# A graph network's first attention pass: one tile in eight looked up by TensorE in place of a gather

## The diff under test

The last tile of each half is no longer gathered. Its source numbers are loaded, VectorE makes a one-hot of the lane, TensorE multiplies three bf16 pieces of the node rows by it into one PSUM bank in two parts (groups 0 to 3, then 4 to 6), VectorE masks the blocks out of PSUM, and TensorE folds them into the place of that tile in `xt`. A small matmul turns the tile back to rows, which ScalarE copies to `xs` for the store. The pieces are cut again after each layer. Masks, fold matmuls and semaphores of the earlier stages are reshaped to match, and one more barrier clears semaphores.

```diff
@@ earlier stages
+        def cut_pieces(dve, one_by_one):
+            left = h_sb
+            for q in range(3):
+                got = pieces[:, q, :].rearrange("p (t d) -> p t d", d=D)
+                one_by_one(dve, dve.tensor_copy(got, left[:, :, :]))
+                if q < 2:
+                    one_by_one(dve, dve.tensor_tensor(tmp[:, :, :], left[:, :, :], got, ALU.subtract))
+                    left = tmp
...
-                            done = pe.matmul(folded[:, 0:wide], fold[0:parts_of(g), :], masked[0:parts_of(g), g, :],
+                            done = pe.matmul(folded[:, 0:wide], fold[:, :], masked[:, g, :],
...
+            if stage == 0:
+                nc.all_engine_barrier()
+                for one in (idx_ready, lanes_ready, found_ready, masked_ready, folded_ready, turned_ready,
+                            rows_ready, rows_out, hot_ready, part_ready, part_added, *g_src_loaded):
+                    nc.sync.sem_clear(one)
+                nc.all_engine_barrier()
@@ first attention pass, SyncE
+                    def far_sources(j, h):
+                        for k in range(2):
+                            sp.dma_start(srcb[:, h, k, :], src_rows[k, bass.ds(j * CHUNKS + (h * HALF + CUT), 1), :
+                                                                    ].to_broadcast([P, P])).then_inc(src_loaded[h], 16)
...
+                    def keep_far(j, h):
+                        sp.wait_ge(s["far_out"], 2 * j + (h + 1))
+                        sp.dma_start(xs_dram[:, bass.ds((j * CHUNKS + (h * HALF + CUT)) * D, D)], xs[:, h, far_cols]
+                                     ).then_inc(far_stored[h], 16)
@@ GpSimd (CUT = HALF - 1)
-                            for u in range(HALF):
+                            for u in range(CUT):
@@ ScalarE
+                    def far_rows_out(j, h, first):
+                        act.wait_ge(s["far_ready"], 2 * j + (h + 1))
+                        if not first:
+                            act.wait_ge(far_stored[h], 16 * j)
+                        act.activation(xs[:, h, far_cols], found[:, 0:D], ACT.Copy).then_inc(s["far_out"], 1)
...
                             turned_out(j, h)
+                            far_rows_out(j, h, first)
@@ VectorE
+                    def mask(j, h):
+                        for g in range(GROUPS):
+                            if g % STRIPS == 0:
+                                dve.wait_ge(s["found_ready"], 4 * j + (2 * h + g // STRIPS + 1))
+                            at = P * (g % STRIPS)
+                            done = dve.scalar_tensor_tensor(
+                                masked[0:parts_of(g), g, :], srcb[0:parts_of(g), h, 1, :], block_of[0:parts_of(g), g:g + 1],
+                                found[0:parts_of(g), at:at + P], ALU.is_equal, ALU.mult)
+                            if g in (STRIPS - 1, GROUPS - 1):
+                                done.then_inc(s["masked_ready"], 1)
...
                     def round_(j, more):
+                        mask(j, 0)
                         spread(j, 1)
+                        lanes_of(j, 1)
                         leaky(j, 0)
+                        mask(j, 1)
...
                             spread(j + 1, 0)
+                            lanes_of(j + 1, 0)
                         leaky(j, 1)
@@ TensorE
+                    def find(j, h, part, first=False):
+                        if part:
+                            pe.wait_ge(s["masked_ready"], 4 * j + (2 * h + 2))
+                        else:
+                            pe.wait_ge(s["lanes_ready"], 2 * j + (h + 1))
+                            if not first:
+                                pe.wait_ge(s["far_out"], 2 * j + h)
+                        for g in range(STRIPS * part, min(STRIPS * part + STRIPS, GROUPS)):
+                            at = P * (g % STRIPS)
+                            for q in range(3):
+                                last = pe.matmul(found[0:parts_of(g), at:at + P], pieces[:, q, P * g:P * g + parts_of(g)],
+                                                 lane_hot[:, h, :], start=(q == 0), stop=(q == 2))
+                        last.then_inc(s["found_ready"], 1)
+
+                    def fold_blocks(j, h):
+                        pe.wait_ge(s["masked_ready"], 4 * j + (2 * h + 3))
+                        for g in range(GROUPS):
+                            last = pe.matmul(xt[far_rows, h, far_at], fold[:, :], masked[:, g, :],
+                                             start=(g == 0), stop=(g == GROUPS - 1))
                         last.then_inc(s["xt_ready"], 1)
 
+                    def turn_back(j, h):
+                        pe.wait_ge(s["xt_out"], 2 * j + (h + 3))
+                        pe.matmul(found[:, 0:D], xz[far_rows, far_at], ident[far_rows, far_rows], start=True, stop=True
+                                  ).then_inc(s["far_ready"], 1)
...
-                        turn(j, 0)
-                        score(j - 1, 1)
-                        project(j, 0)
-                        turn(j, 1)
-                        score(j, 0)
-                        project(j, 1)
+                    def half(j, h, before, after):
+                        turn(j, h)
+                        find(j, h, 1)
+                        if before is not None:
+                            score(*before)
+                        fold_blocks(j, h)
+                        turn_back(j, h)
+                        project(j, h)
+                        if after is not None:
+                            find(*after, 0)
```

More of the change, by code:

```diff
@@ L119, in build @@
         fold = sb(top, "fold", [P, D])
+        pieces = sb(top, "pieces", [NP5, 3, NT5 * D], BF16)
         loads = Count(sem("constant_loads"))
@@ L130, in link, with parts_of @@
             eng.wait_ge(chain.sem, chain.by(instruction))
+        def cut_pieces(dve, one_by_one):
[6 more added lines that the diff above has]
+                    left = tmp
+        def parts_of(g):
+            return D * min(STRIPS, NT5 - STRIPS * g)
         def layer_norm(dve, act_steps, scale=None):
@@ L671, in build @@
         sums = sb(rec_stack, "sums", [D, 2, WIN])
-        pieces = sb(rec_stack, "pieces", [NP5, 3, NT5 * D], BF16)
         def window_starts(eng, bases, j, h):
@@ L717, in _ @@
                     if stage != 0:
[L718 to L724, removed]
+                        cut_pieces(dve, link)
                 @block.scalar
@@ L1096, in _ @@
                     half(TPC - 1, 1, None)
+        idx_ready = sem("g_idx_ready")
+        lanes_ready = sem("g_lanes_ready")
+        found_ready = sem("g_found_ready")
+        masked_ready = sem("g_masked_ready")
+        folded_ready = sem("g_folded_ready")
+        turned_ready = sem("g_turned_ready")
+        rows_ready = sem("g_rows_ready")
+        rows_out = sem("g_rows_out")
+        hot_ready = sem("g_hot_ready")
+        part_ready = sem("g_part_ready")
+        part_added = sem("g_part_added")
+        g_src_loaded = [sem(f"g_src_loaded{h}") for h in range(2)]
         def gather_and_aggregate(stage):
@@ L1113, in gather_and_aggregate @@
                 rows = ps(st, f"rows{stage}", [P, 512])
-                idx_ready = sem(f"idx_ready{stage}")
-                src_loaded = [sem(f"src_loaded{stage}{h}") for h in range(2)]
                 gathered = [sem(f"gathered{stage}{h}") for h in range(2)]
[L1117 to L1126, removed]
                 def next_half(j, h):
                     return (j, 1) if h == 0 else (j + 1, 0)
-                def parts_of(g):
-                    return D * min(STRIPS, NT5 - STRIPS * g)
                 @block.sync
@@ L1141, in load @@
                                              "(o t) e -> o (t e)", o=1).to_broadcast([P, wide])
-                                         ).then_inc(src_loaded[h], 16)
+                                         ).then_inc(g_src_loaded[h], 16)
                     for h in range(2):
@@ L1261, in _ @@
                     link(dve, dve.memset(sums[:, :, :], 0.0))
+                    link(dve, dve.memset(masked[:, GROUPS - 1, :], 0.0))
                     dve.sem_inc(part_added, 8)
@@ L1279, in lanes_of @@
                     def lanes_of(j, h):
-                        dve.wait_ge(src_loaded[h], 32 * j + 32)
+                        dve.wait_ge(g_src_loaded[h], 32 * j + 32)
                         dve.tensor_scalar(lane_hot[:, h, :], srcb[0:NP5, h, 0, :], lanes[0:NP5, 0:1], None, ALU.is_equal
@@ L1410, in build @@
                  "part_ready", "part_added", "products", "stored", "att_zeroed", "y_ready", "colsum", "peaked", "lowered", "raised",
-                 "summed", "logged", "ends_in", "ends_out", "cleared")
+                 "summed", "logged", "ends_in", "ends_out", "cleared",
+                 "lanes_ready", "found_ready", "masked_ready", "far_ready", "far_out")
         s = {n: sem("l_" + n) for n in names}
@@ L1415, in build @@
         xs_stored = [sem(f"l_xs_stored{h}") for h in range(2)]
```

(64 more changed lines are left out.)

## The program it belongs to

```python
def _gatv2(x, src, dst, Wl, Wr, att, bias):          # x: 3125x32, 8 heads of 32
    xl = (x @ Wl).reshape(-1, H, C)
    xr = (x @ Wr).reshape(-1, H, C)
    e = leaky_relu(xl[src] + xr[dst], 0.2)
    logits = einsum('ehc,hc->eh', e, att)
    m = segment_max(logits, dst)
    p = exp(logits - m[dst])
    alpha = p / segment_sum(p, dst)[dst]
    out = segment_sum(alpha[:, :, None] * xl[src], dst)
    return out.mean(axis=1) + bias
# three times: x = bn(leaky_relu(gatv2(x)) + x); the third without the leaky_relu
```

## Where the time went without the edit

| | value |
|---|---|
| profiled execution | 10688.55 us, span 10686.7 us |
| granted TensorE clock, mean | 0.764 |
| PE busy | 7578.6 us (71%) |
| DVE busy | 7037.2 us (66%) |
| POOL busy | 7058.2 us (66%) |
| ACT busy | 2352.4 us (22%) |
| L1496, gathers of the first pass | 2448, 2369.1 us busy |

### One profiled run, no edit

One profiled execution on the slowest core, in us unless ns is written; L12 is line 12 of the kernel. 1 busy time (PEld: TensorE's weight loads), 2 busy tenths in 40 slices (PEclk: granted clock), 3 DMA queues, 4 the chain that ended last, 5 costly groups with the idle time before them and its releaser, 6 DMA issues. The chain is left out here.

```text
span 10686.7 us, 219506 instructions
## 1 busy us (share of the span) xinstructions
PE 7578.6 (71%) x59621; PEld 5573.7 (52%) x59621; DVE 7037.2 (66%) x17925; ACT 2352.4 (22%) x6625; POOL 7058.2 (66%) x7472
## 2 busy tenths in 40 slices
PE   1677775999899995699945554875555685555487
PEld 1677775666444443466633333773333574333377
DVE  9899996777799996777733336863333883333686
ACT  0111111001122220001112222422222342222242
POOL 0677775677566660077747775977777795777597
PEclk9755555999555557799967777987777897777798
DMA  0110111111222221011123331003333002333100
GB/s 6 10 11 10 10 10 44 29 29 29 56 73 74 72 64 52 5 29 28 27 66 89 89 87 41 27 21 92 89 89 79 20 26 55 89 87 89 44 26 21
DMA packets 892203, 506.00 MB, mean 47 GB/s; under 512 B 601959, under 2 KB 837537, under 8 KB 891136
## 3 DMA queue, kind: packets, MB, share of 16 engines
q1 hardware_dynamic: 714658, 421.91, 14.2%
q0 software_dynamic: 170336, 83.53, 5.3%
q10 hardware_dynamic: 7166, 0.08, 0.2%
HBM read 437.13 MB, written 66.85 MB: 47 GB/s over the span
## 5 line engine op out<-in xcount | busy, mean ns | idle before, releaser
L1496 POOL DMA_INDIRECT xs<-node_table,idx x2448 | 2369.1, 968 | 1072.9 <-issue 776.5
L1158 POOL DMA_INDIRECT xs<-node_table,idx x1224 | 1237.4, 1011 | 1009.5 <-ACT idx L1168 603.9
L1558 DVE SCALAR_TENSOR_TENSOR act_z<-z,act_z 128x1024 f32<-128x1024 f32 x612 | 721.0, 1220 | 1762.5 <-ACT act_z L1524 1760.1
L1789 POOL TENSOR_TENSOR peak<-alpha,xs_again 128x256 f32<-128x256 f32 x2142 | 1520.4, 745 | 222.1 <-ACT alpha L1810 216.3
L1603 PE MATMUL xt<-ident,xs 128*32 128x128 f32 x4896 | 538.8, 390 | 1529.1 <-DMA xs<-node_table,idx 1320.1
L1854 PE MATMUL acc<-peak 128*128 128x128 f32 x9792 | 1318.4, 287 | 215.4 <-DVE sums L1876 209.8
L1854 PEld LDWEIGHTS acc<-peak 128*128 128x128 f32 x9792 | 1196.8, 192 | 332.7 <-DVE sums L1876 293.0
L1603 PEld LDWEIGHTS xt<-ident,xs 128*32 128x32 f32 x4896 | 418.2, 155 | 1775.6 <-issue 1540.2
L530 POOL DMA_INDIRECT records_by_destination<-recd_in,row_in x800 | 1071.4, 1339 | 367.9 <-issue 229.4
L973 POOL DMA_INDIRECT messages_by_source<-m_msgs,m_rows x816 | 785.5, 963 | 499.9 <-issue 313.1
L1876 DVE TENSOR_TENSOR sums<-sums,acc 128x256 f32 x2448 | 889.1, 414 | 249.6 <-PE acc L1854 246.6
(11 more groups left out here) (267 smaller groups left out, 12843.1 us busy)
## 6 DMA issues: line engine op xcount, KB each, us to landing
locb<-loc_rows SPq DMA_DIRECT2D x306, 512.0 KB
xs<-node_table,idx POOLq DMA_INDIRECT x3672
m_locb<-loc_rows SPq DMA_DIRECT2D x102, 512.0 KB
xwin<-node_table SPq DMA_DIRECT2D x2448, 16.0 KB
gathered<-xs SPq DMA_DIRECT2D x306, 128.0 KB
xs_again<-gathered SPq DMA_DIRECT2D x306, 128.0 KB, 2.1
srcb<-src_rows SPq DMA_DIRECT2D x408, 64.0 KB, 2.8
c_sent_in<-messages_by_source SPq DMA_DIRECT2D x4, 3366.0 KB, 21.7
```

The lines of the kernel that those rows point to most:

```text
L1158: pool.indirect_dma_start(out=xs[:, h, D * u:D * u + D], out_offset=None, in_=htab, in_offset=bass.IndirectOffsetOnAxis(ap=idx[:, h, u:u + ...
L1496: pool.indirect_dma_start(out=xs[:, h, D * u:D * u + D], out_offset=None, in_=htab, in_offset=bass.IndirectOffsetOnAxis(ap=idx[:, h, u:u + ...
L1789: pool.tensor_tensor(W[:, h, v, :].rearrange("p (k f) -> p k f", f=D), alpha[:, h, at:at + HEADS].unsqueeze(2).to_broadcast([P, HEADS, D]) ...
```

## On the chip

The kernel now needs 3.9% more time.

The changed kernel takes 11105.42 us (median; 11102.08 to 11110.32) against 10690.13 us before: a ratio of 1.0389, 95% interval 1.0371 to 1.0407, slower by 415 us.

A forecast was written before the change was run, and what follows sets the result against it. GpSimd's gathers, 10.4 us a half round, were taken to bound before, and a 12.6 us ring through the other engines after. To 10690 us came 673, less 90, plus some 15; the forecast was 11310 us, range 11080 to 11600.

The forecast's parts named there:

- GpSimd paces before, and one gather less would save about 396 us: First attention pass: eight gathers take 10.4 us a half round, seven 9.07; 1.3 us less in each of 306 halves.
- That saving is lost inside the longer ring: First attention pass: GpSimd's 9.07 us for seven gathers fits inside the 12.6 us chain through the other engines.
- The ring is 12.6 us: First attention pass, project to next project through TensorE, VectorE and ScalarE: 12.6 us against 10.4, 2.2 us more a half.
- The fold stands behind the score: TensorE's program order in a half: fold after score (2.0 us); fold 1.6 us plus 0.2 to drain, then copy to xz.
- A busier TensorE gives back about 0.3 us a half, 90 us: First attention pass: a busier TensorE may be granted more clock, returning about 0.3 us a half round, 90 us.
- 673: First attention pass: us added by the longer chain, 2.2 us more in each of 306 halves.
- Cutting the pieces and the extra barrier add some 15 us: After each layer: cutting the node-row pieces again, with one more barrier, adds some 15 us.

## Looking back

### Why the prediction was right about the direction, and where its sum was off

**The main cause.** A half round of the first attention pass took 10.35 us before (3137.2 us over 3 x 101 intervals), paced by GpSimd's eight gathers. After the change it takes 11.72 us (3551.8 us over the same), paced by a ring through TensorE, VectorE and ScalarE: project (the matmuls into `z`), leaky (the leaky ReLU), four masks, second part of the look-up, score together with the last three masks, fold, copy to `xz`, turn back, project. The three passes together take 414.6 us more, out of 421.8 us between the two profiled executions (415 us between the medians). That the order of the work closes this ring, and that the amount of work does not set the time, is shown by making the first four masks ahead of leaky: the same instructions took about 465 us less and ended at a ratio of 0.9954 to the kernel before.

**"GpSimd paces before, and one gather less would save about 396 us": right.** With seven gathers and no look-up, the eighth tile's rows left at zero, the kernel took 10286.83 us, ratio 0.9631, 394 us less.

**"That saving is lost inside the longer ring": right.** With the look-up kept and the eighth gather issued again into a spare buffer the kernel took 11091.88 us, ratio 1.0385 against the change's 1.0389. The gather had become free to add, so taking it away had earned nothing.

**"The ring is 12.6 us": the steps were right, the sizes of some were too large.** One full turn in the changed kernel's trace against the forecast, in us:

| step | forecast | trace, full clock |
|---|---|---|
| project's start to the end of leaky | 6.0 | 5.44 |
| four masks and hand-over | 1.1 | 1.09 |
| second look-up, until the score | 0.8 | 0.51 |
| score, until the fold | 2.0 | 1.22 |
| fold and drain | 1.8 | 1.75 |
| copy and its hand-over | 0.7 | 0.65 |
| turn back | 0.2 | 0.33 |
| sum | 12.6 | 10.99 |

Of the 1.6 us too many, 1.34 lie in the two terms that were read from the old trace as they stood: a project of 2.52 us and a score of 2.0 us. They had run at a granted clock of 0.61 and 0.70, as the windows of the kernel before around them show (same columns: length, busy times, then the clock, DMA share and GB/s), and at 1.00 the same project takes 1.99 us and the score 1.15.

```profile
6000.40:6006.60 6.20, 6.09 (x72) 4.15 (x72) 0.67 (x1) 0.69 (x2) 4.67 (x6) 0.61 0.22 47
6011.40:6017.00 5.60, 5.49 (x72) 3.68 (x72) 0.49 (x1) 1.01 (x3) 4.38 (x5) 0.70 0.24 50
```

The first four masks and the fold, halved from wider shapes of an earlier stage, came out within 0.05 us.

**"The fold stands behind the score": right, but it also stands behind the last three masks, which the forecast's ring left out.** These masks wait for the second look-up, run beside the score and end with it at the full clock (6016.97 and 6016.96 us in one half). In each of the three passes the fold's weight loads waited for them 67 or 68 times out of 102, about 23.5 us a pass. With the first four masks made ahead of leaky this branch no longer binds: the fold began 0.91 us after the score's start and not 1.22. With the 2.0 us put down for the score this branch would have been covered; with the 1.15 us that the score takes at the full clock it is not.

**"A busier TensorE gives back about 0.3 us a half, 90 us": the term that was mis-sized.** No row was given for the 0.3. The mean clock in the pass rose from 0.76 to 0.92 (5600 to 6400 us), and against 12.6 us the mean half took 0.9 us less, about 270 us in all. Of the 0.9, about 0.6 is the clock's, twice what was forecast: the 1.34 us above, less the 0.73 us by which the mean half of 11.72 us still exceeds 10.99. The other 0.3 is mostly the second look-up, 0.51 us where 0.8 was put down. So the three passes grew by 415 us and not by 583 (673 - 90), which is 168 of the 205 us between the forecast of 11310 us and the measured 11105. A further 22 us stand in no term, as 10690 + 673 - 90 + 15 gives 11288 and not 11310. The last 15 are the smaller growth outside the passes and the difference between profiled executions and medians.

**What the clock took nevertheless.** The loss has two parts. The ring at the full clock, 10.99 us, is 0.64 us longer than the 10.35 us before: about 190 us in 303 intervals. The mean of 11.72 us is 0.73 above 10.99: about 220 us. The second part comes from TensorE waiting about 2.76 us for masks in a half, after which the granted clock sometimes falls to its lower level, 1.2 of 2.4 GHz, and the fold takes, in one such half, 2.92 us in place of 1.72. In the first pass 50 of 101 halves took 11.0 us and the others 12.0 to 13.3. Filling that wait with 14 passes that repeat a fold already done held the clock at 1.00, brought all 101 halves to 11.0 us and made the changed kernel about 214 us faster; the same 14 passes placed inside the ring made it about 595 us slower. The Trainium skill, "TensorE: Matmul & The Clock Gate", section "What's actually happening", says that the lower clock is the default and that activity lifts it. The pair of runs agrees: clock 0.92 with the wait left empty, 1.00 with it filled.

**"Cutting the pieces and the extra barrier add some 15 us": about half.** Everything outside the three passes adds 7.2 us: 16.9 us between the first and third pass, where the pieces are cut again, 1.1 us at the end, and 10.8 us less ahead of the first pass. Where these last 10.8 us come from was not tried.

### What to carry to other kernels

Before work is moved off the engine that sets the pace, write down the ring that the program order closes through the others. Work that has to wait for one half's last stage, and that the next half's first stage waits for, adds its whole length, however idle its engines are on average: a second fold in that place cost 1.95 us a half. Here the first four masks only had to be placed ahead of leaky to take about 465 us off, and that order was still worth only 50 us against the kernel before, since its mean half of 10.13 us is hardly shorter than GpSimd's 10.35. Durations of TensorE are to be read together with the granted clock of their own stretch, as a change that makes it busier also makes them shorter.

### What the runs showed of the hardware that was not expected

More matmuls made the changed kernel faster: 4284 passes that change nothing took about 214 us off, as they stood in TensorE's wait of 2.76 us for masks and kept the clock at 1.00.

A wait of the same 2.76 us did not always have the same effect. Behind one the granted clock was 0.71 over 5.8 us, behind the next it was 1.00, with the same instructions ahead of both and a clock of 1.00 ahead of both.

The fold's 14 passes of 128 columns took 1.72 us at the full clock, 0.12 each, while the score's 32 passes of the same width took 1.15 us, under 0.04 each. The fold writes one group of 32 partitions only, the score four in turn. The Trainium skill, "TensorE: Matmul & The Clock Gate", section "Why this matters for your kernels", says that small outputs placed in distinct groups of 32 PSUM partitions run concurrently. These two durations agree with it; the fold spread over groups was not tried.
